# Feed-forward layer: the input of the next but one batch is turned by VectorE blocks and transfers through DRAM

### Which function is being tuned?

```python
h = _layernorm(x, axis=-1) * (1 + ca) + sa
x = x + ga * _L0_attn_ref(h, W_Q, W_K, W_V, W_O)        # 16 causal heads of 128
h = _layernorm(x, axis=-1) * (1 + cb) + sb
x = x + gb * _L0_ffn_ref(h, ...)

def _L0_ffn_ref(x, ...):                                # xf is x as (tokens, 256)
    gate = xf @ Wg + bg                                 # 8 experts' logits, 6 kept by top_k
    ...
    w = probs[:, :n] * routed_mask                      # 6 routed experts
    g = jnp.einsum('td,ndh->tnh', xf, Wgate) + bgate
    u = jnp.einsum('td,ndh->tnh', xf, Wup) + bup
    h = jax.nn.silu(g) * u
    eo = jnp.einsum('tnh,nhd->tnd', h, Wdown) + bdown
    routed_out = jnp.einsum('tnd,tn->td', eo, w)
    share = jax.nn.silu(xf @ Ws_up + bs_up) @ Ws_down + bs_down
    return (routed_out + share).reshape(b, s, d)
```

### What was edited?

TensorE's transposes of batches 2 to 7 are removed. In their place VectorE turns 32x32 blocks of the normalised batch into `ht32` (`second_turn`), SyncE stores the blocks to DRAM and loads them back by four transfers into `xin` with features on the partitions (`turn`), and ScalarE applies scale and shift from there (`second_modulate`). Statistics, normalisation and block turns of batch b + 2 stand behind the rests of experts 0, 1 and 2 in loop round b, and the routing weights move behind `glu(b, 2)`. For batch 2 the blocks are turned just before loop round 1, and its transfers are issued behind the spread of batch 1's routing weights. Batch 1 keeps its TensorE transposes.

```diff
+    t_dram = nc.dram_tensor("t_dram", [P, NT * D], F32).ap()
...
+            def turn(b):
+                sp.wait_ge(f_turned, (b - 1) * NT)
+                sp.dma_start(t_dram, ht32[:].rearrange("p c n -> p (c n)")).then_inc(f_turned_stored, DMA_INC)
+                sp.wait_ge(f_turned_stored, (b - 1) * DMA_INC)
+                quads = t_dram.rearrange("(q i) (c g n) -> g i c q n", i=Q, c=DC, g=QUADS)
+                for g in range(QUADS):
+                    sp.dma_start(xin[g * Q:(g + 1) * Q].rearrange("p t d -> p (t d)")
+                                 .rearrange("p (c q n) -> p c q n", c=DC, q=QUADS), quads[g]).then_inc(f_turned_loaded, DMA_INC)
...
                     if b + 2 < B:
-                        sp.wait_ge(f_ln_psum, b * DC + DC)
+                        if b == 0:
+                            sp.wait_ge(f_ln_psum, DC)
+                        else:
+                            sp.wait_ge(f_ht32_ready, b * DC + DC)
                         sp.dma_start(xin[:], rows(x1, b + 2)).then_inc(f_x_loaded, DMA_INC)
...
+                    if b >= 1 and b + 2 < B:
+                        turn(b + 2)
                     if b + 1 < B:
                         weights_to_dram(b + 1)
...
                         weights_spread(b + 1)
+                    if b == 0:
+                        turn(2)
...
-                        if n == 3 and b + 2 < B:
+                        if n == 1 and b + 2 < B:
                             second_norm_rstd(b + 2)
...
+            def second_modulate(b):
+                act.wait_ge(f_turned_loaded, (b - 1) * QUADS * DMA_INC)
+                turned = xin[:].rearrange("p t d -> p (t d)").rearrange("p (c q t j) -> p c t q j", c=DC, q=QUADS, t=NT)
+                for c in range(DC):
+                    act.activation(ht32[:, c, :].rearrange("p (t q j) -> p t q j", t=NT, q=QUADS), turned[:, c],
+                                   ACT.Identity, bias=mod_t[:, 2 * DC + c, b:b + 1],
+                                   scale=mod_t[:, 3 * DC + c, b:b + 1]).then_inc(f_ht32_ready, 1)
...
                     if b + 1 < B:
-                        second_evacuate(b + 1, MISC)
+                        second_modulate(b + 1)
                     hi(b - 1, NE - 1)
...
+            def second_turn(b):
+                dve.wait_ge(f_ln_ready, b)
+                dve.wait_ge(f_ht_split, b - 1)
+                turned = ht32[:].rearrange("p c n -> p (c n)").rearrange("p (r t j) -> p r t j", t=NT, j=Q)
+                for t in range(NT):
+                    dve.transpose(turned[:, :, t, :], xin[:, t, :].rearrange("p (r j) -> p r j", j=Q)).then_inc(f_turned, 1)
...
                 second_apply(2)
+                second_turn(2)
                 glu(0, 5)
...
                     lo(b, 0)
+                    if b + 2 < B:
+                        second_statistics(b + 2)
                     glu(b, 1)
...
                     lo(b, 1)
+                    if b + 2 < B:
+                        second_apply(b + 2)
+                    glu(b, 2)
                     if b + 1 < B:
                         weights(b + 1)
-                    glu(b, 2)
                     lo(b, 2)
                     if b + 2 < B:
-                        second_statistics(b + 2)
+                        second_turn(b + 2)
                     glu(b, 3)
                     lo(b, 3)
-                    if b + 2 < B:
-                        second_apply(b + 2)
...
                     more = b + 1 < B
-                    if more:
-                        pe.wait_ge(f_ln_ready, b + 1)
-                        pe.wait_ge(w_rows_ready, b * 2 + 2)
-                        pe.wait_ge(logit_read, b + 1)
-                        for c in range(DC):
-                            second_transposes(b + 1, c, MISC[c])
                     shared_up(b, 0)
...
                         pe.wait_ge(f_ht_split, b + 1)
+                        pe.wait_ge(w_rows_ready, b * 2 + 2)
+                        pe.wait_ge(acc_gated, B + 1)
                         logits(b + 1, MISC[0])
```

More of the change, by code:

```diff
@@ L257, in both_layers @@
         f_ln_ready = sem("f_ln_ready")
+        f_turned = sem("f_turned")
+        f_turned_stored = sem("f_turned_stored")
+        f_turned_loaded = sem("f_turned_loaded")
         f_ln_psum = sem("f_ln_psum")
```

### What does the profiler show before the change?

The page is one execution under the profiler, slowest core; times in us unless marked ns, Lnnn a source line. Parts: engine busy times, 40 slices in busy tenths (PEclk is TensorE's granted clock), DMA queues, the critical chain, the costliest instruction groups (busy, mean ns, idle before and its releaser), DMA issues.

```text
span 1550.3 us, 27516 instructions
## 1 busy us (share of the span) xinstructions
PE 1517.4 (98%) x9432; PEld 1367.2 (88%) x9432; DVE 1035.1 (67%) x2860; ACT 901.6 (58%) x1914; POOL 1038.9 (67%) x1014
## 2 busy tenths in 40 slices
PE   7899999999999999999999999999999989999998
PEld 5789989999998999998999999999999878888887
DVE  5676676767666767675767666766676876656543
ACT  4676556656665666565655656665656664544442
POOL 3897777677777777776777777777778773434332
PEclk9999999999999999999999999999999999999999
DMA  6554545445544454445444544454455442232231
GB/s 252 164 162 137 183 150 171 135 146 152 164 136 140 152 173 138 137 150 163 133 141 150 164 136 137 152 170 146 136 151 178 145 157 82 95 97 82 83 109 41
DMA packets 172430, 220.58 MB, mean 142 GB/s; under 512 B 12331, under 2 KB 168019, under 8 KB 171907
## 3 DMA queue, kind: packets, MB, share of 16 engines
q1 hardware_dynamic: 172290, 218.84, 44.9%
HBM read 126.42 MB, written 92.37 MB: 141 GB/s over the span
## 4 chain that ended last, share of the span: by engine, by line
PE 86%; DMA 4%; DVE 4%; ACT 3%; issue 1%; SPq 1%; POOL 0%; POOLq 0%; DVEq 0%
PE psum L1156 83%; DMA p_dram<-blocks 2%; DMA pt_lo<-p_dram 2%; ACT probs L645 1%; DVE blocks L894 1%; SPq L382 1%; ACT pt_hi L620 1%; PE psum L1165 1%; PE psum L1323 1%; DVE kt_lo L849 0%; DMA stage<-in_wo 0%; DVE qt_lo L849 0%; PE psum L1317 0%; DVE z_lo L900 0%; ACT qt_hi L615 0%
## 5 line engine op out<-in xcount | busy, mean ns | idle before, releaser
L500 POOL TENSOR_SCALAR probs<-probs,inv_sum 128x512 f32<-128x512 f32 (+3 forms) x512 | 262.9, 533 | 267.3 <-DVE inv_sum L940 267.3
L487 POOL TENSOR_TENSOR pt_lo<-pt_lo,pt_hi 128x1280 fp32r<-128x1280 f32 x128 | 378.5, 2957 | 29.3 <-ACT pt_hi L620 28.6
L645 ACT ACTIVATE probs<-probs,neg_max 128x512 f32<-128x512 f32 (+3 forms) x512 | 281.8, 552 | 176.9 <-DVE neg_max L918 176.9
L620 ACT ACTIVATE pt_hi<-pt_lo 128x1280 fp32r<-128x1280 f32 x128 | 163.1, 1274 | 152.1 <-DMA pt_lo<-p_dram 151.7
L894 DVE STREAM_TRANSPOSE blocks<-probs 128x384 f32<-128x384 f32 (+2 forms) x640 | 236.6, 416 | 9.2 <-POOL probs L500 8.4
L918 DVE CUSTOM_DVE_ANT_0 probs<-psum,mask 128x512 f32<-128x512 f32 (+3 forms) x512 | 220.7, 485 | 6.9 <-PE psum L1156 6.2
L1156 PE MATMUL psum<-ht_hi,ws_hi 128*128 128x512 f32 x512 | 202.6, 396 | 0.0
L1156 PE MATMUL psum<-ht_lo,ws_hi 128*128 128x512 f32 x512 | 202.2, 395 | 0.0
L1156 PE MATMUL psum<-ht_hi,ws_lo 128*128 128x512 f32 x512 | 202.1, 395 | 0.0
L900 DVE TENSOR_TENSOR z_lo<-psum,z_hi 128x512 fp32r<-128x512 f32 x128 | 88.4, 691 | 161.2 <-ACT z_hi L626 161.0
L1156 PE MATMUL psum<-kt_hi,qt_hi 128*128 128x512 f32 (+3 forms) x512 | 171.0, 334 | 14.2 <-DVE v_lo L965 7.2
(11 more groups left out here) (189 smaller groups left out, 3859.6 us busy)
## 6 DMA issues: line engine op xcount, KB each, us to landing
p_dram<-blocks SPq DMA_DIRECT2D x128, 640.0 KB, 3.1
pt_lo<-p_dram SPq DMA_DIRECT2D x512, 160.0 KB, 3.1
wqk<-w_dram SPq DMA_DIRECT2D x8, 768.0 KB, 5.0
stage<-w_dram SPq DMA_DIRECT2D x8, 768.0 KB, 5.1
xin<-in_x SPq DMA_DIRECT2D x8, 512.0 KB, 4.7
xres<-in_x SPq DMA_DIRECT2D x8, 512.0 KB, 5.3
x_dram<-y SPq DMA_DIRECT2D x8, 512.0 KB, 4.3
xin<-x_dram SPq DMA_DIRECT2D x8, 512.0 KB, 4.4
```

What stands on the lines that cost most here:

```text
L487: pool.tensor_tensor(flat[1], flat[1].bitcast(F32), flat[0], ALU.subtract).then_inc(pt_split, 1)
L500: pool.tensor_scalar(row, row, inv_sum[:, t:t + 1], 1.0, ALU.mult, ALU.mult).then_inc(p_norm, 1)
L620: act.activation(pt_hi[h % 2][:].rearrange("p r s q -> p (r s q)"), pt_lo[h % 2][:].bitcast(F32).rearrange("p r s q -> p (r s q)"), ACT.Copy)\
L645: act.activation(row, row, ACT.Exp, bias=neg_max[:, t:t + 1], scale=-1.0, accum_out=row_sum[:, t:t + 1]).then_inc(p_exp, 1)
```

### What were the times without the change?

| what | value |
|---|---|
| median of three executions | 1547.59 us (1545.78 to 1547.67) |
| profiled execution, its own time | 1552.31 us |
| its span in the profile | 1550.3 us |
| PE busy | 1517.4 us, 98% of the span |
| DVE busy | 1035.1 us, 67% |
| ACT busy | 901.6 us, 58% |
| POOL busy | 1038.9 us, 67% |
| mean granted clock of TensorE | 0.995 |

### What was predicted before the run?

TensorE was taken to bound the feed-forward layer. Removed transposes -5.2, TensorE's wait for batch 2 +8.7, misses and clock +1.5 gave +5.0 us, so 1552.6 us, with a range of 1548.0 to 1560.0 us.

### Did it help?

Change in run time: +0.55%.

The changed kernel takes 1556.88 us (median of four runs, 1555.85 to 1557.97) against 1547.12 us before. The ratio is 1.0055, 95% interval 1.0041 to 1.0069: slower by 0.55%, or 8.5 us with a range of 6.3 to 10.7 us. The profiled execution took 1555.85 us and its span is 1553.8 us. Its mean granted clock of TensorE is 0.993 (0.995 before), PE is busy for 1512.8 us (1517.4), DVE for 1053.4 us (1035.1).

The account below looks back on a forecast made before the run.

Parts of the forecast that it names:

- What the transposes are worth: Head of each of six feed-forward rounds: removing eight TensorE transposes, 0.87 us a set, gains 5.2 us.
- the first round trip: Batch 2's store to DRAM and loads back: data at 1313.6 us, too late for expert 5's down product.
- The time at which TensorE arrives there: Expert 5's down product, begun at 1308.53 us before, would without the transposes begin at 1307.7 us.
- The wait's size: TensorE, before expert 5's down product, stands still for 8.7 us until the values come at 1316.4 us.
- The round trip (store and four loads): Batch 2 through DRAM: store 3.1 us, loads 3.1 plus 1.2 for issuing; taken as 9 us beside the weights' spread.
- four turns of 0.4 us: VectorE's block turns of batch 2, at most 0.4 us each, from normalisation's end at 1303.3 to 1304.6 us.
- ScalarE's order as part of the cause: ScalarE waits in order for batch 2, needs 1.45 us for modulation and only then rounds expert 5's values.
- Later rounds: Batches 3 to 7: round trips hidden with about 1 us to spare; 1.5 us allowed for misses and clock.

### Why was the prediction right in its direction and short in its size?

The main cause of the slower time is one wait. Batch 2's turned input comes too late for round 1: ScalarE, which works through its list in order, waits for it, and behind it in the list stands the rounding of expert 5's hidden values, which TensorE's next down product needs. TensorE stands still for 11.4 us and then runs at the low clock for about 4 us. With batch 2 alone turned by TensorE as before, and the other five by block turns and DRAM, the kernel took 1544.41 us against 1546.87 us before and 1556.88 us for the full change. Traces count 8.85 us more between the normalisation of batch 2 and the end: -4.5 for six sets of transposes, +11.4 for the wait, +1.9 for the low clock. With batch 2's transfers issued ahead of the spread of batch 1's routing weights, the wait of 7.3 us and 1.8 us of low clock give +4.6, and that trace counts 4.66 us more than before.

- **What the transposes are worth: -5.2 predicted, -4.5 measured.** The prediction took the 0.87 us that the chain gives each set of eight. With all turns left out, the six rounds got 4.53 us shorter, 0.755 each. A set's share of the chain was larger than what taking it out gives back.
- **That the first round trip is not hidden: right.** The prediction counted batch 2's way from the end of its normalisation against the start of the down product, and named the wait, its place and its releaser. The time at which TensorE arrives there held within 0.2 us: predicted 1307.7, measured 1302.48, which is 1307.83 on the clock of the trace before.
- **The wait's size: 8.7 us predicted, 11.4 measured. This is the term that was sized too small.** The round trip (store and four loads) was taken as 9 us and took 11.6 (1299.45 to 1311.04). The prediction saw that the spread of the routing weights was under way beside it, but left only 1.6 us for that (9 less 3.1, 3.1 and 1.2). The store behind the spread of the routing weights needed 6.8 us, and with the same store issued ahead of the spread it needed 2.6, the wait was 7.3 and the kernel took 1551.74 us. The four loads needed 4.8 us, since each costs SyncE 0.6 us to issue and not the 0.4 that was allowed. The rest of the path was sized well, though four turns of 0.4 us end at 1304.9 and not at the 1304.6 of the prediction: they took 1.44 us.
- **ScalarE's order as part of the cause: incomplete.** The prediction said that ScalarE, waiting in order, holds back expert 5's values. That is what the trace shows, but another order doesn't help. With those values and the first work of batch 1 moved ahead of the modulation the kernel took 1556.20 us: the wait of 11.1 us moved to the logits of batch 2, which need the same data. The lateness of the data is the cause; the order only chooses who shows it.
- **Later rounds: 1.5 us allowed for misses and the clock.** The later rounds had no miss. The prediction had their data arrive just where ScalarE asks for it, with about 1 us to spare. ScalarE did wait for it, 0.4 to 1.2 us in each round, and in round 2, where it waited longest, the rest that the down product needs ended at 1348.33 and the product began at 1349.11, so 0.8 us were to spare. The clock alone took 1.9 us. That an allowance made for both came near it is in part luck.

So the sum was +5.0 and came out as +8.85: 0.7 us of missing gain, 2.7 us of a longer wait and 0.4 us of clock.

Three things stay open. The timed medians stand 9.8 us apart and the traces' stretch 8.85; the attention part varies by some microseconds from run to run (its end, by the normalisation of batch 2, lies between 1293.28 and 1300.95 us in six traces), and the interval of the ratio covers both. It is not known why the same store took 8.4 us in one trace and 6.8 in another, at the same place behind the same transfers. Nor is it known why the low clock lasted 5.8 us behind one wait and 4.1 behind another of nearly the same length.

### What carries over to other kernels?

When work is taken off the bounding engine and put into a longer way over others, cost the first use by itself: the steady rounds have a whole round to hide it in, the first one has what is left behind its input. Here five rounds won 3.9 us together and the first lost 12.7. Look as well at what is already queued ahead of a transfer that has become urgent, and before changing an engine's order ask who needs the late data next; and count the low clock behind a long wait of TensorE with the wait, at about half of the time for which it lasts.

### What did the runs show of the hardware?

- A store of 512 KB landed after 2.6 to 3.4 us when SyncE had issued nothing for about 10 us before it, and after 6.8 and 8.4 us when it was issued 1.5 us behind two transfers of 768 KB each.
- Behind waits of 7.3, 11.4 and 11.1 us TensorE's granted clock was 0.50, and it stayed there for 3.9, 4.1 and 5.8 us more. That cost 1.8, 1.9 and 3.0 us, about half of the time at the low clock.
- A load of 128 KB cut into 512-byte rows took SyncE 0.57 to 0.66 us to issue. For a load of 512 KB in 1 KB rows it was 0.37 us for `xin` in most rounds and 0.51 us for `xres`, so the pieces alone don't set it.
